# A fused vision, text and mixture-of-experts layer on one core: another order at the seam between attention and experts, and another order of the setup

## The chip, the cores and the metric

The kernel runs on one core of a Trainium2 chip. The metric is the device time of one execution in microseconds (us), median over runs. The profiled execution is one more run, with its own time.

## The reference, cut to what matters

```python
h = concat([patch_embed(x) + pos, txt_embed(x_txt)], axis=1)   # 64 images x 229 rows x 128
h = h + gau(layernorm(h))      # gated attention: silu(xn @ uv_w), squared-relu scores, u * (kernel @ v) @ o_w
t = layernorm(h)
shared = sum over 2 experts of gelu(t @ sw1 + sb1) @ sw2, + sb2.sum(0)
logits = t @ gate_w.T + gate_b ; top 2 of 8 experts, softmax weights
h = h + shared + sum over the two chosen experts of weight * (gelu(t @ rw1 + rb1) @ rw2 + rb2)
```

The text embedding of a token is the sum of three table rows; their indices are hashes of the token and of its one to three predecessors, modulo 25000.

## The kernel before

**Stages.** The 64 images are worked on in 32 pairs. First comes attention for all pairs. Then the shared experts for `EARLY_PAIRS` = 18 pairs (the early pairs), while GpSimd scatters rows of the second choice into per-expert regions of a DRAM tensor, `slots_dram`. Then 122 tiles of 256 rows go through the routed experts. Last come the shared experts for the other 14 pairs (the late pairs), while the routed results are read back from `y_dram`, summed, weighted, added to `acc` and stored.

**Attention as a software pipeline.** Each engine runs its own program. `steps(eng, step, ...)` calls `step(i, ...)` for i from -3 to 35; in step i an engine handles parts of pairs i+3 (patch embedding), i+2 (first norm), i+1 (projection, scores), i (attention output, second norm) and i-1 (transposes of the normed rows `x2_columns`, router logits). Steps 8 to 23 are a hardware loop, the rest is unrolled. The order in a step is written by hand. Near the end, parts drop out, so a step has less work between a producer and its consumer. `between` calls part of the shared experts' work for pairs 0 and 1 after steps 31 and 32.

**The front.** VectorE (`vector`) first clears the eight PSUM banks (L514) and `hn` (L515), waits for the position table, and then works out the hashes (L525 to L551). GpSimd waits for them, copies the group's three indices (`hash_now`, L401), gathers the table rows with three indirect DMAs (L406, L411) and adds them (L419, L421). The transposed sum goes into `hT`, and only then can the first pair's rows be made (`to_rows`, L899). SyncE issues the direct loads: pair 0's image, the patch weights, the positions, ten loads of weights, four of the output biases `b2_in`, and then pair 1's image. In GpSimd's step, `sum_text` (which waits for a gather) stands ahead of `front_powers` (L473), which VectorE needs for the first norm. After GpSimd's step -2 stands `sum_biases`: five operations (L445 to L453) that make the 16-bit high and low parts of the output biases.

**The seam.** After attention ScalarE computes exp of the router scores, waits until VectorE has made the tags of the second choice (`tag_2nd`), and then tags the rows of each pair (`tag_rows`, L1403): pairs 0 and 1 before early pair 2, and pairs 2i-2 and 2i-1 inside early pair i. It can tag a pair only after SyncE has loaded its rows (`load_rows`, L1281), and GpSimd scatters them afterwards (L1352). SyncE's queue has, ahead of `load_rows(0)`:

```python
sp.wait_ge(filled, 2)
sp.dma_start(slots_dram[SPARE:SPARE + TILE, :]..., fill[:, :, :]).then_inc(fill_out, 16)
```

and `filled` is raised by two memsets that stand in GpSimd's queue behind all first-choice scatters (L436). For an early pair, TensorE does eight `up` products (L1098 to L1100, three matmuls each) and, after every second one, one quarter of the `down` product of the pair before (L1128 to L1134). ScalarE's gelu (L1106) reads the `up` banks; VectorE splits the result into two 16-bit parts (L1115, L1117) and adds `down` to `acc` (L1142). Inside `up_free`, `up` f of pair k waits for gelu number 8k+f-3. Pairs 2 to 17 are a loop of two pairs a turn on TensorE.

**Into the tiles and the end.** SyncE issues the two loads for the late pairs, which wait for all early `up` products, then waits for all scatters, then loads tiles (L1295). TensorE does `down` of the last early pair, transposes tiles 0 and 1 (L1643), and starts (L1655). In the late pairs `combined(k)` spreads 31 of the 32 image pairs to be combined over late pairs 2 and up.

## Time and profile before

| | us |
|---|---|
| median of 3 runs | 1488.55 (1488.40 to 1493.88) |
| profiled execution: own time | 1490.24 |
| profiled execution: span | 1488.2 |
| TensorE busy | 1277.7 (86%) |
| VectorE busy | 996.9 (67%) |
| GpSimd busy | 895.4 (60%) |
| ScalarE busy | 814.0 (55%) |
| mean granted TensorE clock | 0.966 of full |

The span runs from the first to the last instruction; the own time is the device time of the same execution, 2.04 us more. Busy shares are means over stages that have different limits, so a stage has to be read on its own.

### The profile page before, as it was taken

The numbers are of one execution on the slowest core, as the hardware profiler recorded it, in microseconds if no ns is written. First come the engines' busy times: TensorE is split into PE (matmuls) and PEld (weight loads), VectorE is DVE, ScalarE is ACT, GpSimd is POOL, SyncE is SP. The second block draws the span as 40 slices with busy tenths as digits, with TensorE's granted clock in tenths as the row PEclk, the third lists the DMA queues.
The fourth block names the chain that finished last, engine by engine and source line by source line (L and its number), as shares of the span: only waits on it lengthen the run. The fifth ranks groups of instructions, "written<-read, shape, count | busy, mean of one in ns | idle before, by whom it ended". The sixth has DMA issues, their size and how long they took to land.

```text
span 1488.2 us, 39374 instructions
## 1 busy us (share of the span) xinstructions
PE 1277.7 (86%) x11910; PEld 1025.2 (69%) x11911; DVE 996.9 (67%) x2603; ACT 814.0 (55%) x1966; POOL 895.4 (60%) x852
## 2 busy tenths in 40 slices
PE   4899998999999987588888888888888888879998
PEld 2777777777777775456666677776777776767776
DVE  4787777778777875366555565565665565658887
ACT  2565655656565654333334365566656666556665
POOL 3547666667676655667676255566555566565654
PEclk8999999999999998799999999999999999999999
DMA  5233433333333212334332222222222222217997
GB/s 151 89 99 122 126 108 107 105 121 122 113 110 107 95 62 72 86 89 112 103 94 81 55 68 65 68 68 65 68 65 64 67 67 66 68 47 141 182 187 153
DMA packets 136928, 142.64 MB, mean 96 GB/s; under 512 B 21342, under 2 KB 116189, under 8 KB 136824
## 3 DMA queue, kind: packets, MB, share of 16 engines
q1 hardware_dynamic: 95800, 93.91, 21.9%
q0 software_dynamic: 36992, 40.97, 11.7%
q10 hardware_dynamic: 4032, 6.57, 1.6%
q8 instruction: 41, 0.67, 0.2%
q14 instruction: 63, 0.52, 0.1%
HBM read 86.38 MB, written 55.96 MB: 96 GB/s over the span
## 4 chain that ended last, share of the span: by engine, by line
PE 51%; issue 16%; DVE 11%; ACT 7%; POOL 6%; another core or an unknown queue 4%; DMA 2%; ACTq 1%; DVEq 0%; SPq 0%; POOLq 0%
PE bank L1655 3%; PE bank L1134 3%; ACT gel_all L1449 3%; PE bank L1133 3%; PE bank L1132 3%; PE bank L1657 3%; POOL slots_dram L436 3%; PE bank L887 3%; PE bank L989 3%; PE bank L1656 3%; PE bank L1678 3%; PE bank L1100 3%; PE bank L1001 2%; PE bank L1677 2%
## 5 line engine op out<-in xcount | busy, mean ns | idle before, releaser
L1363 POOL DMA_INDIRECT y_dram<-y_sb,y_row x244 | 286.5, 1174 | 219.5 <-ACT y_sb L1440 105.6
L1449 ACT ACTIVATE gel_all<-bank,b 128x256 f32<-128x256 f32 x488 | 196.3, 488 | 112.9 <-remote 70.7
L1106 ACT ACTIVATE gel_all<-bank,b 128x458 f32<-128x458 f32 x256 | 155.6, 640 | 180.3 <-PE bank L1100 103.4
L1573 DVE CAST hid_all<-gel_all 128x1024 f16<-128x1024 f32 x122 | 88.8, 728 | 189.1 <-ACT gel_all L1449 176.5
L1134 PE MATMUL bank<-w_hi,hid_all 128*117 128x128 f16 (+1 forms) x1024 | 189.3, 225 | 8.6 <-issue 8.6
L1133 PE MATMUL bank<-w_lo,hid_all 128*117 128x128 f16 (+1 forms) x1024 | 189.5, 226 | 6.6 <-issue 6.6
L1132 PE MATMUL bank<-w_hi,hid_all 128*117 128x128 f16 (+1 forms) x1024 | 189.1, 225 | 3.6 <-issue 3.5
L1655 PE MATMUL bank<-xT_r,w_hi 128*128 128x256 f16 x488 | 135.1, 277 | 61.0 <-issue 29.0
L1352 POOL DMA_INDIRECT slots_dram<-row_bufs,slot_2nd x128 | 148.8, 1162 | 61.9 <-issue 36.9
L1676 PE MATMUL bank<-w_hi,hid_all 128*128 x976 | 176.6, 222 | 2.2 <-issue 2.2
L1677 PE MATMUL bank<-w_lo,hid_all 128*128 x976 | 173.9, 221 | 3.6 <-issue 3.5
L1678 PE MATMUL bank<-w_hi,hid_all 128*128 x976 | 173.8, 221 | 2.5 <-issue 1.5
L1115 DVE CAST hid_all<-gel_all 128x916 f16<-128x916 f32 x128 | 84.3, 659 | 119.4 <-ACT gel_all L1106 100.1
L436 POOL DMA_INDIRECT slots_dram<-row_bufs,slot_1st x128 | 133.9, 1046 | 45.6 <-issue 37.3
L1575 DVE TENSOR_TENSOR hid_all<-gel_all,hid_all 128x1024 f16<-128x1024 f32 x122 | 149.5, 1226 | 4.2
L1132 PEld LDWEIGHTS bank<-w_hi,hid_all 128*117 128x117 f16 (+1 forms) x1024 | 140.5, 137 | 16.4 <-issue 11.0
L1133 PEld LDWEIGHTS bank<-w_lo,hid_all 128*117 128x117 f16 (+1 forms) x1024 | 140.8, 137 | 7.0 <-issue 6.9
L1117 DVE TENSOR_TENSOR hid_all<-gel_all,hid_all 128x916 f16<-128x916 f32 x128 | 142.4, 1113 | 4.4
L1134 PEld LDWEIGHTS bank<-w_hi,hid_all 128*117 128x117 f16 (+1 forms) x1024 | 140.8, 138 | 6.0 <-issue 6.0
L1657 PE MATMUL bank<-xT_r,w_lo 128*128 128x256 f16 x488 | 134.7, 276 | 4.4 <-issue 4.1
L1656 PE MATMUL bank<-xT_r,w_hi 128*128 128x256 f16 x488 | 134.5, 276 | 3.5 <-issue 3.5
L1440 ACT ACTIVATE y_sb<-bank,rows_r 128x128 f32<-128x128 f32 x244 | 78.7, 387 | 80.1 <-remote 49.9
(179 smaller groups left out, 3346.6 us busy)
## 6 DMA issues: line engine op xcount, KB each, us to landing
xin<-in_xmain SPq DMA_DIRECT2D x32, 771.8 KB
rows_r<-slots_dram SPq DMA_DIRECT2D x122, 130.0 KB
x2r_dram<-row_bufs SPq DMA_DIRECT2D x32, 260.0 KB, 2.6
row_bufs<-x2r_dram SPq DMA_DIRECT2D x32, 260.0 KB
x2t_dram<-x2T SPq DMA_DIRECT2D x32, 229.0 KB, 3.0
x_cols<-x2t_dram ACTq DMA_DIRECT2D x28, 229.0 KB, 4.2
wstage<-in_ffn_w SPq DMA_DIRECT2D x32, 160.0 KB
xin<-in_xrest SPq DMA_DIRECT2D x32, 128.6 KB
```

Of the source, the lines that this page charges most:

```text
L436: pool.indirect_dma_start(out=slots_dram, in_=rows_1st[0:m, buf, c, :], in_offset=None, out_offset=bass.IndirectOffsetOnAxis(ap=slot_1st[0 ...
L1132: pe.matmul(dst, hi, self.w_hi[:, w], start=False, stop=False)
L1133: pe.matmul(dst, hi, self.w_lo[:, w], start=False, stop=False)
L1134: last = pe.matmul(dst, lo, self.w_hi[:, w], start=False, stop=f == self.NG - 1)
L1363: pool.indirect_dma_start(out=y_dram, in_=y_sb[:, s, c, :], in_offset=None, out_offset=bass.IndirectOffsetOnAxis(ap=y_row[:, s, c:c + 1], ...
L1449: act.activation(gel[:, s8 % 2, f, :], up_bank[s8 % 2][half][:, (f % 2) * TILE:(f % 2 + 1) * TILE], ACT.Gelu, bias=b1[:, bass.ds((e + SHAR ...
L1655: pe.matmul(dst, hi, xT[:, s8 % 4, 0, :], start=True, stop=False)
L1656: pe.matmul(dst, hi, xT[:, s8 % 4, 1, :], start=False, stop=False)
L1657: last = pe.matmul(dst, lo, xT[:, s8 % 4, 0, :], start=False, stop=True)
L1676: pe.matmul(part, h_hi, w2_hi, start=False, stop=False)
L1677: pe.matmul(part, h_hi, w2_lo, start=False, stop=False)
L1678: last = pe.matmul(part, h_lo, w2_hi, start=False, stop=f == NF - 1 and c == TILE_CH - 1)
```

## The change

At the front: VectorE clears only three banks before the hashes, the other five after them; `hn` is no longer cleared; TensorE waits for three banks, and for all at its first `uv`. The load of pair 1's image moves ahead of the ten weight loads, the loads of the first two expert weight blocks ahead of the bias loads. `sum_text` moves behind `front_powers`. `uvw_low` moves from before VectorE's steps into step -3. The bias area becomes two rows of 128 partitions, its clearing moves behind GpSimd's constants, and each of the five parts of `sum_biases` gets a step of its own, 2 to 6.

At the seam: from step 29 on (`drains`), `x2_columns` on TensorE stands behind `project(i, 0)`, and `columns_hi` on ScalarE behind two `uv` parts. Step 31 and what follows are written out: the eight `up` products of pair 0 and the first two of pair 1 are spread over the gaps of attention's last pair, with the gelus and splits to match; pair 0's wait for weight blocks goes from 32 to 20. The rows of pairs 0 to 3 are loaded ahead of the wait for the fill. Only pair 0 is tagged before early pair 2; pair 1 is tagged in pair 2, pair 2 in pair 3, and pairs 2i-5 and 2i-4 in pair i. The clearing of `scratch` (then 4096 columns, now 5120) moves behind all second-choice scatters. `EARLY_PAIRS` becomes 19; pair 18 stands behind the loop. Tile loads 0 to 7 go ahead of the late pairs' loads, and tiles 0 and 1 are transposed between the two halves of the last early `down`.

```diff
-EARLY_PAIRS = 18
+EARLY_PAIRS = 19
@@ SyncE, attention
+            load_x(1, 1)
             sp.wait_ge(zeroed, 1)
...
-            load_x(1, 1)
             load_w(0, 0)
             load_w(1, 1)
+            sp.wait_ge(b2_zeroed, 1)
@@ GpSimd, attention
-            pool.memset(b2_in[:, 0:B2_COLS], 0.0).then_inc(b2_zeroed, 1)
...
+            pool.memset(b2_space[:, 0:2 * B2_COLS], 0.0).then_inc(b2_zeroed, 1)
...
-                if last_ahead:
-                    sum_text(j + 2)
                 if exists(i):
                     mid_powers(i)
                 if exists(i + 3):
                     front_powers(i + 3, 1 - p)
-                if isinstance(i, int) and i == -2:
-                    sum_biases()
+                if last_ahead:
+                    sum_text(j + 2)
+                if isinstance(i, int) and 2 <= i < 2 + B2_STEPS:
+                    sum_biases(i - 2)
@@ VectorE, attention
-            for b in range(8):
+            for b in range(FIRST_BANKS):        # 3; banks 3 to 7 after the hashes
                 own.did(dve.memset(bank[b][:, :], 0.0))
-            own.did(dve.memset(hn[:, :, :, :], 0.0))
...
+            b = PAIRS - 1
+            gate(b, 0, 1)
+            gate(b, 1, 1)
+            top(b - 1, 0)
+            slots(GROUPS - 2, 0, 16 * (b - 3))
+            middle(b)
+            mid_variance(b)
+            between(dve, 0)
+            mid_shift(b)
+            between(dve, 1)
+            top(b, 1)
+            choose(GROUPS - 1)
+            between(dve, 2)
+            slots(GROUPS - 1, 1, 16 * (b - 3))
+            between(dve, 3)
@@ ScalarE, attention
+            second_norm(b - 1, (b - 1) % ROW_BUFS)
+            columns_hi(b - 1, 0)
+            weights_hi(b, 1)
+            between(act, 0)
+            second_norm(b, b % ROW_BUFS)
+            columns_hi(b, 1)
+            between(act, 1)
@@ TensorE, attention
+                if exists(i - 1) and drains(i):
+                    x2_columns(i - 1, (q - 1) % 4)
...
+            av(b, 0)
+            av(b, 1)
+            between(pe, 0)
+            x2_columns(b - 1, (b - 1) % ROW_BUFS)
+            project(b, 0)
+            project(b, 1)
+            rank(GROUPS - 2)
+            logits(b - 1)
+            between(pe, 1)
+            x2_columns(b, b % ROW_BUFS)
+            between(pe, 2)
+            logits(b)
+            between(pe, 3)
+            rank(GROUPS - 1)
+            between(pe, 4)
@@ SyncE, experts
-            sp.wait_ge(filled, 2)
-            sp.dma_start(slots_dram[SPARE:SPARE + TILE, :]..., fill[:, :, :]).then_inc(fill_out, 16)
             for i in range(PAIRS):
                 load_rows(i)
+                if i == ROWS_BUFS - 1:
+                    sp.wait_ge(filled, 2)
+                    sp.dma_start(slots_dram[SPARE:SPARE + TILE, :]..., fill[:, :, :]).then_inc(fill_out, 16)
...
             for t in range(TILES):
                 load_tile(t)
+                if t == TILE_BUFS - 1:
+                    sp.wait_ge(early.up_done, NG * EARLY_PAIRS)
+                    late.load(sp, 0, 0)
+                    late.load(sp, 1, 1)
@@ ScalarE, experts
+                half = {2: (None, 1), 3: (None, 2)}.get(i, (2 * i - 5, 2 * i - 4))
                 for f in range(NG):
                     early.gelu(act, i, f)
-                    if f == 2:
-                        tag_rows(2 * i - 2, (2 * q + 2) % ROWS_BUFS)
-                    if f == 6:
-                        tag_rows(2 * i - 1, (2 * q + 3) % ROWS_BUFS)
+                    n = half[f // 4] if f % 4 == 2 else None
+                    if n is not None and n < PAIRS:
+                        tag_rows(n, n % ROWS_BUFS)
@@ TensorE, experts
+            if part < 3:
+                for f in (range(0, 3), range(3, 6), range(6, NG))[part]:
                     early.up(pe, 0, 0, f)
+            for f in range(0, 2) if part == 3 else range(2, NG):
+                if f == 2:
+                    pe.wait_ge(done.b2_up, B2_STEPS)
+                    early.down(pe, 0, 0, 0)
+                early.up(pe, 1, 1, f)
+                if f > 2 and f % 2 == 1:
+                    early.down(pe, 0, 0, f // 2)
...
-            for c in range(4):
-                early.down(pe, EARLY_PAIRS - 1, 1, c)
+            for c in range(2):
+                early.down(pe, EARLY_PAIRS - 1, (EARLY_PAIRS - 1) % 2, c)
             for t in range(AHEAD):
                 transposes(t, t)
+            for c in range(2, 4):
+                early.down(pe, EARLY_PAIRS - 1, (EARLY_PAIRS - 1) % 2, c)
```

## Rows read from the trace of the kernel before

**Rows 1.** Windows: stretch, length, busy time (instructions) by engine, clock, DMA share, GB/s.
```profile
120.00:560.00 440.00, 404.37 (x2569) 323.80 (x2568) 342.23 (x1374) 258.83 (x553) 289.76 (x304) 0.99 0.34 106
621.10:835.90 214.80, 183.81 (x1923) 134.69 (x1924) 132.22 (x184) 79.26 (x157) 146.71 (x126) 0.93 0.34 93
1358.00:1474.00 116.00, 111.72 (x1317) 85.70 (x1316) 96.59 (x133) 81.72 (x197) 65.40 (x52) 0.99 0.93 183
```

**Rows 2.** DMA busy tenths, 0 to 40 us, one digit a microsecond.
```profile
DMA  0077899979267999998810000220005688510066
```

**Rows 3.** Timeline of the front: start, length, engine, line, operation, [idle before <- what ended it].
```profile
1.24 1.16 POOL L369 MEMSET acc<- 64x1280 f32 x1
...
8.94 0.19 DVE L525 CAST tsh<-tshi 128x64 f32<-128x64 int32 x1
...
11.39 0.21 DVE L551 TENSOR_TENSOR hashes<-hsh,hq 128x48 uint32<-128x48 f32 x1
...
11.76 0.19 POOL L401 COPY hash_now<-hashes 128x3 uint32<-128x3 uint32 x1 [6.98 <-DVE hashes L551]
...
15.73 0.95 POOL L411 DMA_INDIRECT emb<-in_emb,hash_now  x1 [0.30 <-issue]
21.66 0.46 POOL L419 TENSOR_TENSOR esum<-emb 128x128 f32<-128x128 f32 x1 [4.97 <-DMA emb<-in_emb,hash_now]
...
35.95 0.67 POOL L419 TENSOR_TENSOR esum<-emb 128x128 f32<-128x128 f32 x1 [5.80 <-DMA emb<-in_emb,hash_now]
...
37.12 1.66 POOL L473 TENSOR_TENSOR rstd<-var,powers 128x8 f32<-128x8 f32 x1
```

**Rows 4.** Timeline beside the bias sums, and L592 one step later.
```profile
39.01 2.52 DVE L592 TENSOR_SCALAR xn<-hn,mv,scl 128x128 f32<-128x128 f32 x4
...
42.73 2.63 POOL L453 TENSOR_TENSOR b<-acc 32x1152 f16<-32x1152 f32 x1
...
46.55 0.74 PE L964 MATMUL bank<-xnT,uvw 128*128 128x458 f16 x3 [2.59 <-DVE xnT L556]
...
54.47 1.12 DVE L592 TENSOR_SCALAR xn<-hn,mv,scl 128x128 f32<-128x128 f32 x4
```

**Rows 5.** Timeline of TensorE in steps 29 and 30: the transposes of the rows.
```profile
537.17 1.03 PE L906 MATMUL bank<-ident,row_bufs 117*128 117x117 f32 x4 [3.41 <-ACT row_bufs L828]
...
554.50 0.62 PE L906 MATMUL bank<-ident,row_bufs 117*128 117x117 f32 x4 [2.20 <-ACT row_bufs L828]
```

**Rows 6.** Timelines of the seam, by engine.
```profile
582.49 1.64 ACT L828 ACTIVATE row_bufs<-acc,shift,rstd 128x128 f32<-128x128 f32 x4
...
613.56 0.39 SPq L1312 DMA_DIRECT2D slots_dram<-fill  x1
...
617.92 0.21 ACT L1403 ACTIVATE row_bufs<-tag_2nd 128x8 f32<-128x8 f32 x1 [13.49 <-DMA row_bufs<-x2r_dram]
...
619.09 1.28 ACT L1106 ACT_TABLE_LOAD   x1
...
621.08 0.56 PE L1098 MATMUL bank<-x_cols,w_hi 128*128 128x458 f16 x1 [15.82 <-ACT gel_all L1106]
```

**Rows 7.** Timelines at the start of the tiles: last scatter, first tile product.
```profile
826.93 0.94 POOL L1352 DMA_INDIRECT slots_dram<-row_bufs,slot_2nd  x1 [0.30 <-issue]
...
845.11 0.28 PE L1655 MATMUL bank<-xT_r,w_hi 128*128 128x256 f16 x1 [1.41 <-DVE xT_r L1580]
```

**Rows 8.** ScalarE queue, one load per pair: early pairs, then late pairs.
```profile
648.00 0.33 ACTq L1089 DMA_DIRECT2D x_cols<-x2t_dram  x1
...
659.62 0.34 ACTq L1089 DMA_DIRECT2D x_cols<-x2t_dram  x1
...
806.62 0.34 ACTq L1089 DMA_DIRECT2D x_cols<-x2t_dram  x1
...
1330.37 0.34 ACTq L1089 DMA_DIRECT2D x_cols<-x2t_dram  x1
...
1454.85 0.34 ACTq L1089 DMA_DIRECT2D x_cols<-x2t_dram  x1
```

More of the change, by code:

```diff
@@ L302, in reaches, with drains, steps @@
             return not isinstance(n, int) or n >= k
-        def steps(eng, step, between=None):
+        def drains(i):
+            return isinstance(i, int) and i + 3 >= PAIRS
+        def steps(eng, step, end=PAIRS + 4):
             lo, hi = 8, PAIRS - 8
@@ L311, in steps @@
                     step(4 * j + q, q % 2, 2 * j + q // 2, q)
-            for i in range(hi, PAIRS + 4):
+            for i in range(hi, end):
                 step(i, i % 2, i // 2, i % 4)
-                if between is not None and i >= PAIRS - 2:
-                    between(eng, i)
         def sync(sp, between):
@@ L1265, in tiles, with sync_between @@
                 step(t, t % 8, t // 4)
-        def sync_between(sp, i):
-            if i == PAIRS - 2:
-                for k in range(2):
-                    sp.wait_ge(done.t_out[k], 16)
-                    early.load(sp, k, k)
+        def sync_between(sp):
+            for k in range(2):
+                sp.wait_ge(done.t_out[k], 16)
+                early.load(sp, k, k)
         def sync(sp):
@@ L1379, in gpsimd, with scalar_between @@
                 sum_y(i)
-        def scalar_between(act, i):
-            if i == PAIRS - 1:
+        def scalar_between(act, part):
+            if part == 0:
                 act.wait_ge(done.w_late, 16)
-                for f in range(NG):
+                for f in range(4):
+                    early.gelu(act, 0, f)
+            else:
+                for f in range(4, NG):
                     early.gelu(act, 0, f)
@@ L1499, in vector_pair, with vector_between @@
             early.accumulate(dve, i - 1, 1)
-        def vector_between(dve, i):
-            if i == PAIRS - 1:
-                for j in range(NJ):
-                    early.split(dve, 0, 0, j)
-            if i == PAIRS:
-                vector_pair(dve, 1, 1)
+        def vector_between(dve, part):
+            early.split(dve, 0, 0, part)
         def vector(dve):
@@ L1516, in pair @@
                 vector_pair(dve, i, parity)
+            for j in range(2):
+                early.split(dve, 1, 1, j)
             dve.wait_ge(done.top_kept, PAIRS)
```

151 lines of the change are left out of this document (83 added, 68 removed).

## The prediction

> **What bounds the kernel now.** I read the windows first. In attention's middle TensorE is busy 404.37 of 440 us and no other engine over 78% [rows 1]: a part of attention is worth something only where TensorE waits for it. The early pairs (621 to 836) are looser, 183.81 of 214.80, and the late ones (1358 to 1474) tight: TensorE 111.72 of 116, with the DMA engines at 0.93. Then I read the timelines where TensorE stands still. There are two large places and a few small ones. At the front, nothing can start on the first pair's rows until the text gather lands [rows 3]. At the seam TensorE stands 15.82 us [rows 6]. The small ones are steps 29 and 30 [rows 5], the start of the tiles [rows 7] and the bias sums [rows 4]. The change touches all of them, so I add them one by one. All sums are made against the profiled execution, span 1488.2, own time 1490.24; the median is 1488.55, 1.7 below it.
>
> **Front, the hashes.** The hash chain runs from 8.94 to 11.60, so it takes 2.66 us [rows 3]. Ahead of it there remain three bank clearings instead of eight and `hn`, and the token load that SyncE issues first. An estimate of its start is 3.1: the cleared banks shrink to three eighths, and the small token load is the first that SyncE issues, before 1 us. So the hashes are there at 5.8, 5.8 earlier. GpSimd was idle 6.98 before its copy at 11.76, so it was ready at 4.78; without the early clearing (1.16 for 1280 columns) and with the later one (2560 columns, 2.3 at that pace) it is ready at 5.9. The copy moves from 11.76 to about 6.0. The third gather was issued at 15.73 and would be at 10.0; it landed for the sum at 21.66, 5 after the end of its issue. That was just when the DMA engines ran dry (digit 0 from 21) [rows 2]. What decides is whether a gather waits for all direct loads queued before it. Those up to the gather (pair 0, weights, pair 1) are over 3 MB and at the pace of the digits done by about 14 to 15; pair 2's image follows behind patches of pair 0 as before. I take a landing at 15.7: **-6.0**. Bounds: -1.5 if it lands with the last load of the burst near 20, -7.5 if it needs 3.5 us from its issue. Pair 1's image ahead of the weights delays the weights by some 3 us, to about 14; their first reader is ScalarE's `uvw16`, which has to be ready by about 17, so this hides; without that cover it would cost at most 3. `uvw_low` in step -3 lies in the wait for the gather too.
>
> The DMA page of the Trainium skill (DMA: Bandwidth & Descriptors, Queues, rings and completion order) says that each DMA engine takes turns between the queues that have work, packet by packet. By that a gather would not wait for the loads queued before it; the trace shows a landing only as the burst ends, at 21 before the change, and by the page's rule the front would give up to 1.5 us more.
>
> **Front, first norm and bias sums.** `front_powers` ran at 37.12, behind the text sum that waited for a gather until 35.95 [rows 3]. Then the bias sums ran on GpSimd until 45.36 (42.73 plus 2.63), and VectorE's `xn` beside them took 2.52 instead of 1.12 [rows 4]. TensorE's next projection, 46.55, had waited 2.59 for VectorE. With both moved, the wait of 2.59 goes, and `xn` 1.4 earlier lets the product before it start earlier: I take **-3.8**, with bounds -2.6 (only the visible wait) and -5. Given back: the same five sums now run on all 128 partitions in steps 2 to 6, at most 2.6 each. GpSimd has 290 of 440 busy [rows 1], about a third of a step of 15 us free, so their own time hides; beside them VectorE may lose up to 1.4 a step, and it has 22% free. I take **+1** (0 to 3; without any cover five times 2.6, 13).
>
> **Steps 29 and 30.** TensorE waits 3.41 and 2.20 for normed rows before `x2_columns` [rows 5]. Moving it behind `project` does not remove this whole: the next `qk` needs the `gate` that VectorE does right after, at about the same time. What moves into the gap is one `uv` product and the transposes themselves: **-2** (0 to -4). The price of a second delay is `logits`, which still has its place behind both.
>
> **The seam.** ScalarE waited 13.49 for the rows of pair 0, until 617.92, tagged two pairs, loaded its table (1.28) and began the gelu that frees TensorE at 621.08 [rows 6]. The rows came late only since `load_rows` stood behind the fill (613.56). Ahead of it, rows 0 need only pair 28's scatter and the store, both over by about 590. So ScalarE goes on at 617.92 - 13.49 = 604.43 plus some 0.5 for the tags: one tag 0.2, table 1.28, gelu 0.6, TensorE at 607.1, **-14.0**. That is a bound from this chain alone. The reordering of step 31 lets pair 0's eight `up` products and the second norm of pair 31 (582.49 before, by my count 578.4) go earlier. But `down` of pair 0 needs the last split, which VectorE now does behind top, choose and slots: I count 591 for its start, as before. So of this only about **-1.5** is left, beside the tags that follow the last gelu (0 to -4; +1.5 if TensorE restarts at the lower clock). The seam in all: -15.5, after the -2 above.
>
> The second tag goes out of the chain, and GpSimd's scatters of the second choice start about 17 us sooner, by the same chain. They end at 827.87 [rows 7]; the new last tag is in pair 18 after its third gelu. I count it at 819, its scatter over at 826 and the tile loads landed at 830, when TensorE still has `down` of pair 17 and half that of pair 18. Slack is about 2 us; the clearing of `scratch` is behind it and ahead of the first y scatter, 25 us away.
>
> **Start of the tiles.** The first tile's product waited 1.41 for VectorE after the transposes, and about as much for ScalarE before that [rows 7]. With half a `down` (2.8) between, both hide: **-2** (0 to -3).
>
> **19 early pairs.** A pair moves from late to early. An undisturbed early pair takes 659.62 - 648.00 = 11.6; the mean over 12 is (806.62 - 648.00) / 12 = 13.2. A late pair takes (1454.85 - 1330.37) / 11 = 11.3 [rows 8]. Pair 18 stands behind the loop and most scatters; I take 12. Late then has 13 pairs and the same 32 combinations, 2.91 a pair instead of 2.67. DMA at 0.93 times 2.91 / 2.67 is 1.01 [rows 1]: just full. I take 8 of the 11.3 as won: 12 - 8 = **+4** (+0.5 if late stays on TensorE, +12 if DMA sets its length).
>
> The page Runtime: NRT & Kernel Launch (Instruction fetch mechanics) of the Trainium skill says that a taken branch out of the fetched window makes the engine wait for its program. The alternation of short and long early pairs in the loop agrees (11.6 beside the mean 13.2), and by it pair 18, being straight code, would take 11.6 and the sum would be 0.4 lower.
>
> **Sum.** -6.0 - 3.8 + 1 - 2 - 15.5 - 2 + 4 = -24.3. 1490.24 - 24.3 = 1465.9 for an execution like the profiled one; for the median 1488.55 - 24.3 = 1464.2. I say **1465**. Its own range by the bounds, taken as independent, is 1458 to 1472.
>
> **Rivals.**
> *The late pairs are held by DMA.* The DMA share of 0.93 speaks for it, that single windows with TensorE busy 96% went along with it speaks against. The late pair is then given back: 8 more, 1473.
> *The gather lands with the burst.* The load pattern of rows 2 for it, the smaller queue ahead of it against. The hashes give 1.5 instead of 6: 1469.5; with DMA-held late pairs too, 1478.
> *The seam's wait only changes its name:* the tag waits for rows behind the first-choice scatters, or the last `down` of pair 0 starts several us later as VectorE does choose and slots first. Against it: rows 0 need only pair 28. It would leave 8 of the 15.5: 1473.
> *Slower than before.* The early pairs pay for the position of the code: 13.2 on average against 11.6 undisturbed, where nothing but "issue" precedes TensorE. If the shifted code made the loop's pairs lose 1.6 more each, 16 pairs give back 25.6, and the whole gain is gone: 1491. The point from which it decides is 1.5 us a pair. Nothing in the trace says that it grows; nothing says that it can't.
>
> **Chances.** As forecast 0.55; late pairs on DMA 0.15; gather with the burst, alone or with it, 0.13; seam's wait renamed 0.08; slower or no gain 0.05; better than forecast (pairs of the loop less disturbed) 0.04. Within 0.5% (7.4 us, about what a measurement of this kernel can tell from no change) is reached only if several fail together or the last rival comes half: 0.04; slower 0.02; faster 0.94. For eight in ten I take 1457 to 1476.
>
> **What would show it.** Right: text sum at about 15.7; `xn` of pair 1 at 1.1 to 1.2; no wait of TensorE over 3 us between 590 and 620 less the front's 9; its `up` of pair 2 number 4 about 26 us earlier than 621; second-choice scatters over before the last early `down`; tiles start near 828; late pairs at about 11.7. Wrong: a text sum near 20; ScalarE's tag still behind a DMA; tile loads that land after TensorE is ready; late pairs over 12 us with ScalarE waiting for `scratch`. The prediction fails most simply by a stage that runs on at its own pace, late pairs first.

## Result and the profile after

The changed kernel is slower: 1503.16 us median (1488.59 to 1507.91, 13 runs) against 1487.26 (13 runs of the kernel before beside them), ratio 1.0094 with a 95% interval of 1.0067 to 1.0121. Forecast were 1465 and a range of 1457 to 1476. Its profiled execution took 1499.17 (span 1497.1), 8.9 more than the profiled one of the kernel before, so the trace shows some two thirds of the 14 us that the ratio stands for. How far single traces of the same code differ is seen in attention: at the milestone of step 22 that is used below, five kernels with one and the same text of attention stand at -2.1, -3.0, -5.5, -7.3 and -7.6 us (e4, e5, e8, e9, e2).

**The front gave 6 of the 9.8 us forecast.** These rows of the kernel after answer to [rows 3, 4]: one operation of the hash chain, the text sum of group 0, `xn` of pair 1, and TensorE's projection of pair 1.

```profile
3.61 1.91 DVE L536 TENSOR_SCALAR hq<-hsh 128x48 f32<-128x48 f32 x1
...
16.64 0.73 POOL L427 TENSOR_TENSOR esum<-emb 128x128 f32<-128x128 f32 x1 [4.35 <-DMA emb<-in_emb,hash_now]
...
34.61 1.11 DVE L604 TENSOR_SCALAR xn<-hn,mv,scl 128x128 f32<-128x128 f32 x4
...
40.34 0.76 PE L1008 MATMUL bank<-xnT,uvw 128*128 128x458 f16 x3
```

The sum comes 5.0 earlier (21.66), `xn` takes 1.11 and not 2.52, the projection comes 6.2 earlier (46.55).

**Then attention loses it all, and more.** ScalarE copies a block of the FFN weights once a step (`w_hi`, L842 before, L873 after), which makes a good milestone. Difference of its start, after less before: step 3 -6.0; step 7 -0.1; step 8 -0.1; step 12 +4.0; step 16 +7.4; step 20 +11.7; step 22 +14.2; step 31 +14.8. There are two slopes: 5.9 us over steps 4 to 7, and 14.3 in the loop, steps 8 to 22. Compare one step of the loop in both traces. First the kernel before, GpSimd and then TensorE's transpose of the text:

```profile
295.38 0.79 POOL L426 TENSOR_TENSOR w_lo<-wstage,w_hi 128x320 f32 x1 [1.53 <-ACT w_hi L842]
296.13 0.46 POOL L419 TENSOR_TENSOR esum<-emb 128x128 f32<-128x128 f32 x1
296.67 0.46 POOL L421 TENSOR_TENSOR esum<-esum,emb 128x128 f32<-128x128 f32 x1
298.56 1.05 POOL L479 TENSOR_TENSOR rstd<-var,powers 128x4 f32<-128x4 f32 x1 [1.44 <-DVE var L652]
300.11 2.11 POOL L473 TENSOR_TENSOR rstd<-var,powers 128x8 f32<-128x8 f32 x1 [0.50 <-DVE var L599]
302.38 0.27 PE L875 MATMUL bank<-ident,esum 128*128 128x128 f32 x1
```

and the kernel after:

```profile
304.10 1.05 POOL L488 TENSOR_TENSOR rstd<-var,powers 128x4 f32<-128x4 f32 x1 [2.39 <-DVE var L664]
305.64 2.11 POOL L482 TENSOR_TENSOR rstd<-var,powers 128x8 f32<-128x8 f32 x1 [0.49 <-DVE var L611]
307.72 0.45 POOL L427 TENSOR_TENSOR esum<-emb 128x128 f32<-128x128 f32 x1
308.25 0.45 POOL L429 TENSOR_TENSOR esum<-esum,emb 128x128 f32<-128x128 f32 x1
308.83 0.32 PE L917 MATMUL bank<-ident,esum 128*128 128x128 f32 x1 [0.77 <-POOL esum L429]
319.09 0.75 PE L1008 MATMUL bank<-xnT,uvw 128*128 128x458 f16 x3 [1.50 <-ACT v_sb L838]
```

Before, the sum was ready at 297.1, and TensorE took it at 302.38 without a wait. Note where it stood: right ahead of GpSimd's wait for a variance, which had 1.44 us left (2.39 with the sum gone from there, in the kernel after), so it cost nothing. Now it stands behind both powers, 3.16 us of work that itself waits for VectorE, and TensorE waits 0.77 for its end at 308.70. From 192 to 432 us TensorE is busy 209.86 us and no longer 220.28. These are two of its waits in that stretch in the kernel after (waiting engine and line, what it waited for: total us, times, longest):

```profile
PE bank L1008 <- ACT v_sb L838: 11.8, 10, 1.5
...
PE bank L917 <- POOL esum L429: 5.0, 7, 0.8
```

and two of the kernel before, in which no wait for `esum` stands:

```profile
PE bank L989 <- ACT v_sb L807: 4.1, 6, 0.7
...
PE bank L964 <- ACT v_sb L807: 2.7, 4, 1.2
```

Seven waits of 0.7 us are 5.0, half of the 10.4 that TensorE is busy less. The other half is spread over its other waits: those for ScalarE's `v_sb` come to 11.8 in place of 6.8 (2.7 and 4.1), those for `row_bufs` to 4.7 in place of 3.1. No single one of them is the follow-up of the late sum: in e1_sum_first below, where the loop loses nothing, the waits for `v_sb` still come to 9.8.

**The seam and after it.** Rows that answer to [rows 6], in the kernel after:

```profile
593.21 1.65 ACT L859 ACTIVATE row_bufs<-acc,shift,rstd 128x128 f32<-128x128 f32 x4 [4.93 <-DVE shift L670]
...
627.06 0.21 ACT L1468 ACTIVATE row_bufs<-tag_2nd 128x8 f32<-128x8 f32 x1 [0.48 <-DVE tag_2nd L1583]
```

The rows are loaded from 600.01, and tag 0 waits for them no more. It comes 9.1 later than before (617.92), in a trace that was 14.8 late at step 31, so the seam gives 5.7 there, and 6.7 at the load for pair 4 (635.18 against 627.12). At the load for pair 5 (646.63 against 648.00) it gives 16.2. TensorE stands at new places, without anything that the profile can name:

```profile
615.84 0.26 PE L1196 MATMUL bank<-w_hi,hid_all 128*117 128x128 f16 x1 [0.48 <-issue]
617.27 0.22 PE L1195 MATMUL bank<-w_lo,hid_all 128*117 128x128 f16 x1 [1.10 <-issue]
618.69 0.22 PE L1196 MATMUL bank<-w_hi,hid_all 128*117 128x128 f16 x1 [1.04 <-issue]
620.12 0.27 PE L1194 MATMUL bank<-w_hi,hid_all 128*117 128x128 f16 x1 [1.04 <-issue]
```

In steps 29 and 30 the wait before the transposes ([rows 5], 3.41 and 2.20) has moved to the `qk` behind them:

```profile
553.35 1.00 PE L1023 MATMUL bank<-qk_sb 128*117 128x229 f32 x4 [3.10 <-DVE uav L646]
569.54 1.00 PE L1023 MATMUL bank<-qk_sb 128*117 128x229 f32 x4 [2.19 <-DVE uav L646]
```

The start of the tiles, to set beside [rows 7]: the last scatter of the second choice, the transposes, which now wait for the tile's rows, and the first tile's product, now without a wait of its own, 11.1 later than before.

```profile
845.02 0.94 POOL L1413 DMA_INDIRECT slots_dram<-row_bufs,slot_2nd  x1 [0.30 <-issue]
...
850.49 0.44 PE L1713 MATMUL bank<-ident,rows_r 128*128 128x128 f32 x2 [2.44 <-DMA rows_r<-slots_dram]
...
856.23 0.28 PE L1725 MATMUL bank<-xT_r,w_hi 128*128 128x256 f16 x1
```

A window in the late pairs, as the third of [rows 1] (stretch, length, busy time of each engine, clock, DMA share, GB/s): TensorE 91% busy and no longer 96%, DMA 0.96 and no longer 0.93.

```profile
1373.00:1485.00 112.00, 102.14 (x1174) 77.47 (x1172) 87.69 (x120) 75.33 (x185) 65.40 (x54) 0.97 0.96 185
```

ScalarE's loads, as in [rows 8], give the length of a pair. The first of these is the load for pair 4, the second that for pair 18, then the first and the last late ones:

```profile
635.18 0.33 ACTq L1151 DMA_DIRECT2D x_cols<-x2t_dram  x1
...
818.15 0.33 ACTq L1151 DMA_DIRECT2D x_cols<-x2t_dram  x1
...
1342.44 0.35 ACTq L1151 DMA_DIRECT2D x_cols<-x2t_dram  x1
...
1465.53 0.34 ACTq L1151 DMA_DIRECT2D x_cols<-x2t_dram  x1
```

Early pairs: 182.97 / 14 = 13.1 (the kernel before, from its load for pair 4 at 627.12 to that for pair 17 at 806.62: 13.8). All of that difference is one interval: from the load for pair 4 to that for pair 5 the kernel before takes 20.9 us and this one 11.5; behind it both take 13.2 a pair. Late pairs: 123.09 / 10 = 12.3 (11.3). From the first late load to the end are 154.7 us with 13 late pairs, and were 157.8 with 14.

### The profile page after: what moved, and what is told of

Read it like the earlier page. It is cut to its first block, busy times and chain, and to the rows that moved or that the text cites. A ratio compares the mean times of both kernels' runs of the same rounds, so it can differ in the third digit from the quotient of the medians.

```text
span 1497.1 us, 39375 instructions
## 1 busy us (share of the span) xinstructions
PE 1281.2 (86%) x11910; PEld 1026.0 (69%) x11911; DVE 994.0 (66%) x2602; ACT 812.9 (54%) x1966; POOL 889.2 (59%) x852
## 3 DMA queue, kind: packets, MB, share of 16 engines
q0 software_dynamic: 36992, 40.97, 11.6%
## 4 chain that ended last, share of the span: by engine, by line
PE 41%; issue 19%; DVE 11%; ACT 8%; another core or an unknown queue 8%; POOL 7%; DMA 3%; ACTq 1%; DVEq 0%; SPq 0%; POOLq 0%
ACT gel_all L1508 3%; PE bank L1727 3%; PE bank L1725 3%; PE bank L1194 2%; PE bank L1196 2%; PE bank L1195 2%; PE bank L1726 2%; DMA scratch<-y_dram 2%; PE bank L1750 2%; PE bank L1162 2%; PE bank L1008 2%; PE bank L1023 2%; PE bank L929 2%; POOL slots_dram L444 2%
## 5 line engine op out<-in xcount | busy, mean ns | idle before, releaser
L1424 POOL DMA_INDIRECT y_dram<-y_sb,y_row x244 | 280.9, 1151 | 213.3 <-ACT y_sb L1499 125.7
L1413 POOL DMA_INDIRECT slots_dram<-row_bufs,slot_2nd x128 | 152.0, 1187 | 74.4 <-issue 37.7
L1725 PE MATMUL bank<-xT_r,w_hi 128*128 128x256 f16 x488 | 134.8, 276 | 58.2 <-issue 20.9
L444 POOL DMA_INDIRECT slots_dram<-row_bufs,slot_1st x128 | 130.8, 1022 | 40.1 <-issue 40.1
L1194 PEld LDWEIGHTS bank<-w_hi,hid_all 128*117 128x117 f16 (+1 forms) x1024 | 139.8, 136 | 16.4 <-issue 10.7
```

The source lines that it names most:

```text
L444: pool.indirect_dma_start(out=slots_dram, in_=rows_1st[0:m, buf, c, :], in_offset=None, out_offset=bass.IndirectOffsetOnAxis(ap=slot_1st[0 ...
L1194: pe.matmul(dst, hi, self.w_hi[:, w], start=False, stop=False)
L1424: pool.indirect_dma_start(out=y_dram, in_=y_sb[:, s, c, :], in_offset=None, out_offset=bass.IndirectOffsetOnAxis(ap=y_row[:, s, c:c + 1], ...
L1725: pe.matmul(dst, hi, xT[:, s8 % 4, 0, :], start=True, stop=False)
```

## The experiments

All ratios are to the kernel before on the same chip. The runs stand in four groups, each with a chip of its own. On the chips of the last two groups the kernel before itself takes 1474 and 1476 us, so only ratios are compared between groups.

### First group: where attention's time went

**e1_sum_first.** The changed kernel, with GpSimd's text sum ahead of the powers again in all steps but -2.

```
+ late_sum = isinstance(i, int) and i == -2
+ if last_ahead and not late_sum:
+     sum_text(j + 2)
  if exists(i):
      mid_powers(i)
  if exists(i + 3):
      front_powers(i + 3, 1 - p)
- if last_ahead:
+ if last_ahead and late_sum:
      sum_text(j + 2)
```

> The changed kernel with one thing undone: in every step of attention but step -2, GpSimd's sum of the text embeddings stands ahead of the two powers again, as in the kernel before. Theory A (the order): of the +20.4 us that the changed kernel loses between step 3 and step 23, the loop's steps 8 to 23 lose +14.3 (from -0.1 at step 8 to +14.2 at step 22, in the steps with text), because TensorE's transpose of the text waits 0.8 to 1.0 us for the sum; with the order undone the loop loses nothing, the weights' copy of step 22 starts at 0 to +1 against the kernel before instead of +14.2, and about 14 us of it reach the end: 1484 to 1491 us against 1503. Rival B (the loop's code lies elsewhere in memory, or its instructions are fetched later): the order changes nothing, step 22 stays at +14, and the time at 1500 to 1505. Rival C (the moved reorder of the bias sums alone slowed the loop): the same as B.

Measured: ratio 0.9971 (0.9945 to 0.9997), span 1479.8. Step 22 of the kernel before, of the kernel after and of this one:

```profile
432.18 0.46 ACT L842 ACTIVATE w_hi<-wstage 128x320 f32 x1
```

```profile
446.37 0.47 ACT L873 ACTIVATE w_hi<-wstage 128x320 f32 x1
```

```profile
432.11 0.47 ACT L876 ACTIVATE w_hi<-wstage 128x320 f32 x1
```

The 14.2 are gone, the span is 17.3 shorter than the changed kernel's 1497.1, and the ratio falls from 1.0094 by 1.2 points, 18 us. Theory A holds. In steps 4 to 7 this kernel still loses 5.8.

**e3_before_sum_last.** The kernel before, with that one part of the change.

```
- if last_ahead:
-     sum_text(j + 2)
  if exists(i):
      mid_powers(i)
  if exists(i + 3):
      front_powers(i + 3, 1 - p)
+ if last_ahead:
+     sum_text(j + 2)
```

> The kernel before with one part of the change alone: the text's sum behind the two powers in all steps of attention. Theory A: the loss of the loop is this part alone, so step 22 starts at +14 or later, and the time is 1487 + 14 to 20 = 1501 to 1507 us. Rivals B and C (code placement, bias sums): no difference, 1485 to 1490.

Measured: ratio 1.0143 (1.0105 to 1.0181), 21 us slower. It is behind the kernel before by 0.6 at step 3, 3.7 at step 7 and 8, and 18.1 at step 22, whose copy is this row:

```profile
450.28 0.47 ACT L842 ACTIVATE w_hi<-wstage 128x320 f32 x1
```

and its own view of waits (192 to 432 us) has the wait of TensorE that the kernel before lacks:

```profile
PE bank L875 <- POOL esum L421: 4.5, 7, 0.8
```

Steps 8 to 22 lose 14.4 here and 14.3 in the changed kernel. Undone, the order gives this back; done alone, it costs this. The two runs leave nothing of the loop's loss to the code's place or to the bias sums. In steps 4 to 7 the order alone loses 3.1 here, but undone in e1_sum_first it gave nothing back there; how it and the bias sums add in those steps is open.

**e2_bias_in_gap.** e1_sum_first, and the five bias sums put where GpSimd waits for ScalarE.

```
- if isinstance(i, int) and 2 <= i < 2 + B2_STEPS:
-     sum_biases(i - 2)
+ if isinstance(i, int) and 0 <= i <= 3:          # ahead of split_w(i, p)
+     for n in ((0, 1), (2,), (3,), (4,))[i]:
+         sum_biases(n)
```

> As e1_sum_first, and besides, the five bias sums moved from the end of steps 2 to 6 into steps 0 to 3, right ahead of GpSimd's subtraction of the FFN weights, where it stands idle 10.7, 6.7, 6.0 and 4.7 us in the changed kernel. Theory A (the bias sums of 0.7 to 2.4 us at the end of a step delay the gather and the split of x2's columns of the next step, and cost most of the +5.9 us of steps 4 to 7): step 7 starts at -6 against the kernel before instead of -0.1, and the time is 3 to 6 us under e1_sum_first's. Rival (those steps lose their time to the order of the text sum, which e1_sum_first already undid): both are the same within 1 us.

Measured: ratio 0.9921 (0.9882 to 0.9959), 0.5 points under e1_sum_first with intervals that touch; the single traces don't show it (spans 1480.3 and 1479.8). The milestones do. Between steps 3 and 7 e1_sum_first loses 5.8 against the kernel before, this kernel 0.5. The first row shows a sum at its old place, in e1_sum_first: 2.36 us at the end of a step, with the next step's gather, split and powers queued behind it.

```profile
146.54 2.36 POOL L462 TENSOR_TENSOR acc<-acc 128x1152 f16<-128x1152 f32 x1
```

The next two are the same sum here, 2.77 us of it, and what is left of the wait that it lies in: 3.31, where the changed kernel had 6.03.

```profile
79.87 2.77 POOL L462 TENSOR_TENSOR acc<-acc 128x1152 f16<-128x1152 f32 x1
85.94 0.79 POOL L434 TENSOR_TENSOR w_lo<-wstage,w_hi 128x320 f16<-128x320 f32 x1 [3.31 <-ACT w_hi L877]
```

So the bias sums cost 5.3 more at the end of a step than in the gap. What they cost in the gap is little: four more kernels with the same attention (e4, e5, e8, e9) go from -0.6 to +1.6 over these steps.

**e4_pairs_18.** e2_bias_in_gap with 18 early pairs.

```
- EARLY_PAIRS = 19
+ EARLY_PAIRS = 18
- half = {2: (None, 1), 3: (None, 2)}.get(i, (2 * i - 5, 2 * i - 4))
+ half = {2: (None, 1)}.get(i, (2 * i - 4, 2 * i - 3))
```

> As e2_bias_in_gap with 18 early pairs instead of 19 (the 31 later tags then go two to a pair from pair 2 on, since the last stood in pair 18). Theory P (an added early pair costs its 12.2 us and the late phase, bound by TensorE, gives back one late pair of 11 to 12): the same as e2_bias_in_gap within 2 us. Rival (the late phase is held by the DMAs of the combine, which stay the same): 18 pairs are 8 to 12 us faster than 19.

Measured: ratio 0.9878 (0.9844 to 0.9912), span 1470.5. It lies 0.43 points under e2_bias_in_gap, less than either interval is wide, so it was measured again (e13_pairs_19).

### Second group: the seam, part by part

**e5_rows_behind_fill.** e4_pairs_18 with the rows' load behind the fill, as in the kernel before.

```
+ sp.wait_ge(filled, 2)
+ sp.dma_start(slots_dram[SPARE:SPARE + TILE, :]..., fill[:, :, :]).then_inc(fill_out, 16)
  for i in range(PAIRS):
      load_rows(i)
-     if i == ROWS_BUFS - 1:
-         sp.wait_ge(filled, 2)
-         sp.dma_start(slots_dram[SPARE:SPARE + TILE, :]..., fill[:, :, :]).then_inc(fill_out, 16)
```

> As e4_pairs_18 (1472.6 us), with one part of the seam undone: SyncE again waits for the fill's memset before it loads the first rows of the second scatter. Theory S (the rows' early load is what brings tag 0 forward; in the kernel before, the tag waited 13.49 us for them): the rows now land behind the fill, tag 0 comes at 612 to 617 instead of 603.9, and the time rises by 6 to 12 us, to 1479 to 1485. Rival F (the rows' load, 4 x 260 KB, fills the DMA engines at 590 to 604 us and holds up TensorE's instruction fetch; pairs 0 and 1 take 12.1 us from down 0 to the last GELU here, 8.5 us in the kernel before): without it these 3.6 us come back, and the rise is only 3 to 8.

Measured: ratio 0.9899 (0.9881 to 0.9917), 0.2 points over e4_pairs_18 with intervals that overlap, and the same span, 1470.5. Theory S is refuted. Tag 0 comes at 607.97, and not for its rows:

```profile
607.97 0.21 ACT L1471 ACTIVATE row_bufs<-tag_2nd 128x8 f32<-128x8 f32 x1 [0.48 <-DVE tag_2nd L1586]
```

The fill itself went out at 600.65, 13 earlier than in [rows 6]. Attention is 3.7 ahead at step 31; the other 9 come with the reordered step, behind which GpSimd ends its first scatters earlier. TensorE's stops put down to "issue" are here too (595.85, 597.29, 598.73, 600.15, 601.59), before the first row is loaded at 601.15. So the burst of rows doesn't make them, which refutes rival F as well.

**e6_rows_ahead_alone.** The kernel before, with this part alone (the reverse of the diff above).

> The kernel before with one part of the change alone: the first four rows of the second scatter loaded ahead of the fill. The prediction gave the whole chain (rows, tag, first pair) 14.0 us. Theory S: tag 0 waits for its rows no more, comes at about 605 instead of 617.9, and up to 12 us reach the end (1475 to 1480). Rival R (the rows still wait for the last first scatters, which GpSimd issues up to 605 us, and for 260 KB loads): they land near 612, tag 0 with them, and the gain is 3 to 6 us (1481 to 1485).

Measured: ratio 0.9991 (0.9969 to 1.0013). No gain, although tag 0 did come at 608.90, 9 earlier (12 against its own step 31), for `tag_2nd` and not for rows. The loads of ScalarE's queue for pairs 4, 5 and 6 show where it went:

```profile
621.23 0.34 ACTq L1089 DMA_DIRECT2D x_cols<-x2t_dram  x1
...
638.78 0.33 ACTq L1089 DMA_DIRECT2D x_cols<-x2t_dram  x1
...
662.07 0.33 ACTq L1089 DMA_DIRECT2D x_cols<-x2t_dram  x1
```

They stand 17.5 and 23.3 us apart; in the kernel before it is 20.9 and 11.6, so that the last of them is 2.5 later than there, and was 5.9 earlier at the first. In the second interval TensorE stops again and again for "issue" and its clock goes down with it. These are two windows of 5 us, TensorE busy 2.29 and 2.39 of 5, clock 0.84 and 0.50:

```profile
645.00:650.00 5.00, 2.29 (x12) 1.08 (x10) 2.33 (x6) 0.64 (x1) 4.09 (x4) 0.84 0.35 101
650.00:655.00 5.00, 2.39 (x16) 1.92 (x15) 0.00 (x0) 0.00 (x0) 3.78 (x5) 0.50 0.38 101
```

**e7_front_alone.** The kernel before with the changed front, the bias sums in the gap, and the seam of before.

> The kernel before with the changed front alone (hashes first, first norm early, bias sums in their new form, in the idle gaps of steps 0 to 3 as in e2_bias_in_gap, text sums first as in the kernel before); seam, order of the tags and 18 early pairs as before. It is e4_pairs_18 without its seam. Theory A: attention 4 to 6.5 us earlier from step 0 to the end of the loop, and all of it reaches the end: 1481 to 1484. The seam then is worth the rest of e4_pairs_18's 18 us: 10 to 13. Rival: the front's lead is lost at the seam, where the rows set the end: 1485 to 1488.

Measured: ratio 0.9955 (0.993 to 0.9981), 6.7 us. Attention runs 6.6 ahead at step 3 and 8.6 at step 31. The front reaches the end.

**e8_one_row_ahead.** e4_pairs_18, with three of the four row loads held until tag 0 is set.

```
  for i in range(PAIRS):
+     if i == 1:
+         sp.wait_ge(tagged, 1)
      load_rows(i)
```

> As e4_pairs_18, but only the first of the four row buffers is loaded ahead; the other three wait until tag 0 is set, so 260 KB and not 1040 KB cross the DMA engines while pairs 0 and 1 are computed. Theory F (the burst of rows starves TensorE's instruction fetch at the seam): from down 0 to the last GELU of pair 1 8.5 to 10 us instead of 12.1, tag 0 at 600 to 602, time 2 to 4 us under 1472.6. Rival (the stalls come from new straight code, whatever the DMAs do): the same 12 us, and the time the same or up to 3 us over, as row 1 is loaded later.

Measured: ratio 0.991 (0.9878 to 0.9942), tag 0 at 604.28, and ScalarE still stands 6.13 before 598.4, for something that its trace doesn't name. Theory F is refuted: as e5 showed, it is not the rows.

### Third group: tags, and the text sum in a gap

**e9_tags_ahead.** e4_pairs_18 with the tags as before: two ahead of pair 2, then two in each pair.

```
- half = {2: (None, 1)}.get(i, (2 * i - 4, 2 * i - 3))
+ half = (2 * i - 2, 2 * i - 1)
  tag_rows(0, 0)
+ tag_rows(1, 1)
```

> As e4_pairs_18, with the tags again as in the kernel before: two ahead of pair 2, then two in each pair, so that the last stands in pair 16 and not in pair 17. Theory T (at 18 early pairs the tiles start when the second scatter has ended, 817.85 us, and not when the early pairs have: from the load for pair 17 to tile 0 are 50.2 us here, 43.1 in the kernel before): the last scatter comes 5 to 10 us earlier and tile 0 with it, and the time falls by 3 to 8 us. Rival (GpSimd needs 6.4 us for the four scatters of a pair of images, 32 x 6.4 = 205 us whatever the tags do, and early pairs held by their tags grow longer): the same as e4_pairs_18 within 2 us.

**e11_sum_in_gap.** e4_pairs_18 with the text sum ahead of `split_w`, in the gap that the bias sums use.

> As e4_pairs_18, with GpSimd's text sum moved the other way: ahead of its subtraction of the FFN weights, where it waits 1.2 to 1.6 us in most steps. Theory A' (GpSimd's order in a step sets the step's length through the powers behind the sum, 0.9 us in each of the 12 steps with text): these steps get up to 0.9 us shorter, attention ends 3 to 9 us earlier, 1464 to 1470 us. Rival (the sum now waits for its gather, issued just ahead, and pushes the subtraction and the powers back; or TensorE and not GpSimd bounds these steps): the same or up to 5 us slower.

**e12_both.** The two together.

> e9_tags_ahead and e11_sum_in_gap together. Theory: the two act in different stages, so their differences to e4_pairs_18 add. Rival: what attention gains, the second scatter or the seam takes back.

Measured: e9_tags_ahead 0.9935 (0.9904 to 0.9965), e11_sum_in_gap 0.9873 (0.9837 to 0.991), e12_both 0.9939 (0.9905 to 0.9973). The text sum in the gap changes nothing that shows (0.9878 without), so theory A' fell. The tags one pair earlier cost 0.6 points instead of winning some, so theory T fell, and the rival's "same within 2 us" with it. What T said of the scatters did come: the last ended at 808.28, 10.5 earlier than in e4_pairs_18, and the first tile's product came 3.4 earlier. (The expectation gave 50.2 and 43.1 us from the load for pair 17 to that product; by the traces it is 45.6 and 38.5, with the same difference.)

The early pairs tell where the time went, but only one place in them. From the load for pair 4 to the last one, they take 13.7 to 14.6 us each on the mean with the tags ahead (before, e3, e6, e7, e9, e12, e15), and 13.1 to 13.5 with the changed kernel's later tags (after, e1, e2, e4, e5, e8, e11, e13, e14). The two sets don't overlap. Leave out the first interval, from the load for pair 4 to that for pair 5, and nothing is left of it: 13.2 to 13.5 in all of them but e6 (14.4). The first interval takes 18.8 to 22.6 us with the tags ahead (17.5 in e6) and 10.7 to 13.9 with the later ones. These windows are that interval and then the twelve pairs behind it, in e9_tags_ahead and in e14_best_again:

```profile
608.89:628.15 19.26, 12.83 (x101) 8.44 (x100) 9.72 (x12) 5.05 (x11) 12.82 (x13) 0.73 0.37 95
628.15:788.41 160.26, 139.26 (x1491) 102.49 (x1489) 99.41 (x143) 59.79 (x121) 111.47 (x97) 0.94 0.37 100
```

```profile
603.24:613.97 10.73, 10.44 (x128) 7.97 (x126) 10.16 (x14) 4.64 (x11) 8.45 (x7) 1.00 0.45 111
613.97:772.94 158.97, 138.56 (x1494) 102.51 (x1492) 98.05 (x140) 59.63 (x120) 112.55 (x98) 0.95 0.38 102
```

8.5 us lie in the first interval, and 1.3 in all twelve others. TensorE's stops of 0.35 us and more for "issue" say the same. In that interval there are 6 to 10 of them with the tags ahead (before, e3, e7, e9, e12, e15), at a granted clock of 0.61 to 0.84, and not one in any of the nine kernels with the later tags. Why tags a pair earlier bring them on there was not settled.

### Fourth group: the pair and the seam again, on one chip

**e13_pairs_19** is e11_sum_in_gap with 19 early pairs, **e14_best_again** is e11_sum_in_gap itself, **e15_old_seam** has the old seam, tags and tile start.

> e11_sum_in_gap with 19 early pairs and the changed kernel's tags (from pair 2 f 6 on, one pair later than with 18). Theory P (the late phase is held by the combine's transfers: its length from the first late load to the end was 157.9 us with 18 and with 19 early pairs in two traces, 154.7 in two others): the added pair costs 12 us less the 0 to 3 us of the late phase and less the 5 us by which 18 pairs wait for the second scatter: 3 to 8 us slower than e14_best_again, 0.2 to 0.55%. Rival (the late phase gives back a whole late pair): the same or faster.

> The text of e11_sum_in_gap once more, as the anchor of this call. Ratio to the kernel before 0.985 to 0.991.

> e14_best_again with the kernel before's seam, tags and tile start (18 early pairs): front, bias sums in the gaps and text sum in the gap stay. Theory S: the seam as a whole is worth 8 to 12 us (0.55 to 0.8%), not the predicted 17.5, so the ratio to the kernel before is 0.7 points above e14_best_again's. Rival (a seam that starts its tags 14 us earlier gives them all at the end): 1.0 to 1.2 points.

Measured: 0.9927 (0.9902 to 0.9951), 0.987 (0.9841 to 0.9898), 0.9947 (0.992 to 0.9973); medians 1464.85, 1454.89, 1468.81. e14_best_again repeats e11_sum_in_gap within 0.03 points.

The 19th early pair costs 0.57 points, 8.4 us; the two intervals leave room for 3 to 14, and the two profiled executions differ by 2.9. A window of late pairs with 19 early ones, and the same with 18:

```profile
1325.00:1440.00 115.00, 104.94 (x1228) 79.64 (x1226) 91.31 (x126) 78.61 (x195) 66.69 (x54) 0.99 0.96 187
```

```profile
1325.00:1440.00 115.00, 110.48 (x1298) 84.40 (x1295) 96.78 (x133) 81.84 (x196) 65.27 (x54) 0.99 0.94 183
```

With 13 late pairs TensorE does 70 matmuls fewer in the same 115 us and the DMA engines stand at 0.96. The waits of ScalarE for the routed results, from 1300 to 1452 us, again with 19 and then with 18 early pairs:

```profile
ACT scratch L1541 <- DMA scratch<-y_dram: 28.2, 17, 3.3
```

```profile
ACT scratch L1541 <- DMA scratch<-y_dram: 15.0, 9, 5.8
```

So the transfers of the combination set more of the pace. The late stage gives back next to nothing for its missing pair: from its first load to the end it takes 154.6 us here and 156.8 with 18.

The old seam costs 0.77 points, 11.4 us, as theory S said; the rival's 1.0 points lie within what the two intervals leave open. At the load for pair 4 e14_best_again leads e15_old_seam by 13.4, at that for pair 5 by 23.1 (the first interval again), at that for pair 17 by 23.4, and at the first tile's product by 12.7. 10.7 are lost at the start of the tiles. This is the transpose ahead of that product in e14_best_again:

```profile
810.40 0.69 PE L1717 MATMUL bank<-ident,rows_r 128*128 128x128 f32 x2 [5.87 <-DMA rows_r<-slots_dram]
```

TensorE is done with the early pairs and waits for tile rows, which wait for the second scatter. That ended at 806.03, having begun at 596.91: 209 us for 32 pairs of images, 6.5 each, on GpSimd. It takes about as long in every kernel here, 209 to 223 us (209.4 in the kernel before, 218.4 in the changed one).

## Why the prediction was wrong

**The step that failed: "First norm and bias sums".** It priced `front_powers` ahead of the text sum at the one place where the sum had waited for its gather, step -2. The same edit holds in every step with text. There the order was already right: the sum lay ahead of a wait that had 1.4 us left, and TensorE's transpose needed it. Nothing in the sum of terms stood for the 14 other steps with text, eight of them in the loop. It cost 14.3 us in the loop, shown from both sides (e1 without, e3 alone: 14.4). The rows for it were in the trace before, at any step: the gap of 1.44 ahead of L479, and the transpose at 302.38 only 5.2 behind the sum, with 3.16 us of powers and their wait to be put between. By these rows the powers end at 302.22 and the sum, 1.0 long, at 303.2, which is 0.8 too late: an estimate of 7 us for the loop's eight steps with text, half of what was measured.

**The same step, bias sums: +1, with a range of 0 to 3.** Measured +5.3 (e2 against e1, in single traces; 7 us by the ratios, with intervals that touch). GpSimd had time to spare, as said, but not at the end of a step. What counted was what stood behind the sums in its queue, not its busy share of a third free. It lies outside the range that I took and under the uncovered 13 that I named.

**First norm, -3.8.** Hardly seen. The whole front is worth 4.2 to 7.2 at step 3 over the kernels that keep it (6.0 after), where -6.0 and -3.8 were forecast together. The wait of 2.59 did go, but the projection came just 6.2 earlier with a sum that came 5.0 earlier, which leaves 1.2 for the norm.

**Hashes, -6.0.** Near: the text sum came at 16.64, 5.0 earlier, for a forecast of 15.7. The hashes were there at 7.2 and not at 5.8. One operation of the chain took 1.91 us (0.19 before) beside the GpSimd clearing of 2560 columns, which ran from 3.25 to 5.47, and which the forecast had moved there without asking what ran beside it. The gather landed ahead of the end of the burst (the DMA share is 0.87, 0.85 and 0.49 in the three microseconds from 16 on, then 0), though the loads of pair 2's image, issued behind it at 13.07, can be what was left. It was not as fast as the bound. By the DMA page of the Trainium skill (DMA: Bandwidth & Descriptors, Queues, rings and completion order) a gather would not wait for loads ahead of it in another queue. GpSimd's wait for the landing was 4.35 us and 4.97 before, which doesn't decide that.

**Steps 29 and 30, -2.** The wait was renamed to `qk`, as the text feared (3.10 and 2.19). Between step 28 and step 31 the changed kernel gains 1.1, and e1_sum_first, with the same code there, loses 0.4: no gain that shows.

**The seam, -15.5 with -14.0 for the rows, and tiles' start -2.** In the changed kernel's trace the seam gives 16.2 by the load for pair 5, near the forecast, and that is luck: it isn't made of the forecast parts. The rows' early load alone gives nothing that can be measured (e6), and undone it costs 0.2 points, within the intervals (e5). Fill and rows come forward with the reordered step by themselves. 9.4 of the 16.2 lie in the one interval between the loads for pairs 4 and 5, which is short in every kernel with the later tags; the sum had no term for it, and the mean of 13.2 that I read from [rows 8] begins behind it.

Of the seam's lead about half reaches the end in a kernel with 18 early pairs: 23.1 us at the load for pair 5, and 11.4 for seam, tags and tile start together (e15 against e14). What I had not followed to its end was GpSimd. I timed its last scatter, 826, by the last tag in pair 18. But its 32 pairs of scatters take 209 us and more from the first, so it is the last to be ready once the early pairs are faster. In the changed kernel too the rows of the first tile landed after TensorE was ready (the 2.44 at 850.49), the sign that I had named.

**19 early pairs, +4.** Measured +8.4 (e13 against e14), with room for 3 to 14. By its size this doesn't choose between +4 and the rival "late pairs held by DMA" (+12), but the signs are the rival's: late pairs took 12.3, not the forecast 11.7, with ScalarE waiting for `scratch`, and the late stage gave back 3.1 us (157.8 to 154.7) where 8 were counted on.

**The terms in one pair of traces.** The difference of the milestones, kernel after less kernel before, adds up to the 8.9 of the spans by itself:

| stretch | forecast | in the traces |
|---|---|---|
| front, to step 3 | -9.8 | -6.0 |
| bias sums, steps 4 to 7 | +1 | +5.9 |
| the loop's order, steps 8 to 22 | none | +14.3 |
| steps 23 to 31 | -2 | +0.6 |
| seam, to the load for pair 5 | -15.5 | -16.2 |
| to the load for pair 17 | none | -1.0 |
| 19th early pair, tiles' start, late pairs | +2 | +11.3 |
| sum | -24.3 | +8.9 |

Each line of it is one trace against one other, and has the scatter of single traces named above; the lines for the loop and the bias sums are those that runs with and without the edit bear out. The ratio says +14.0 with 4 either way. The slower rival that I named, code position in the early pairs, did not come: from pair 5 on they take 13.2 as before.

**The version to keep** is e14_best_again: the changed front and seam, 18 early pairs, text sum and bias sums in the gap ahead of `split_w`. It takes 0.987 of the kernel before's time (0.9841 to 0.9898), and by the ratios 2.2% less than the changed kernel. e4_pairs_18, with the text sum in its old place, is as fast within the noise.

## What to carry to other kernels

An edit of an engine's order inside a step function acts in every step. Price it in the steady step first, by the slack of each consumer there, and only then at the place it was made for. Work put on an engine "with a third of its time free" is free only in front of a wait of that engine, where the profile shows idle time; at the end of a step it delays everything queued behind. A stretch of waiting can vanish without a gain if the next stage has its own pace: look for the queue that takes longest from its first to its last instruction (here the scatters of 32 pairs, 6.5 us a pair) before adding up what the chain ahead of it gives.

## What the runs showed of the hardware

TensorE stops in straight code for nothing that the profile names, in steps of 1.43 us: 615.84, 617.27, 618.69, 620.12 in the kernel after, and likewise in e5 before any row is loaded. The Trainium skill (Runtime: NRT & Kernel Launch, Instruction fetch mechanics) says that sequential prefetch is hidden by the pace of issue and that a taken branch breaks it. Whether these stops are fetches no run here shows; if so, straight code isn't exempt.

What they go with is GpSimd's indirect DMAs (gathers and scatters). Count the stops of 0.35 us and more behind 60 us: in the sixteen traces they are 64 to 98 each, and every one has an indirect DMA within the 4 us before it. In the early pairs that says little, since 91% and more of all time is like that. The late pairs say more. The last indirect DMA of the kernel before ends at 1333.8 us, and in the 154 us that follow, with the same products on TensorE and the DMA engines at 0.83 to 0.95, there is no such stop. Nor is there one in any other trace from 4 us behind its last indirect DMA on, with 150 to 156 us left. That an indirect DMA is needed for a stop is what this suggests, and it isn't enough for one: attention has them ahead of some 65% of its time and 0 to 4 stops from 100 to 560 us. No run here has an early stage without scatters, so the cause stays open.

The granted clock was 1.00 from 650 to 660 us of the kernel before, where TensorE was busy 9.0 of 10 us, and 0.50 in the window of e6 where it was busy 2.39 of 5. At 0.50 (1.2 GHz, the lower of its two levels) matmuls of 458 columns start 0.38 us apart, as at 621.08, 621.44 and 621.82 behind the wait of 15.82 in the kernel before; at 1.00 they start 0.19 apart (655.69, 655.88, 656.08). Where the clock is down beside the stops, as in the window of e6, they cost more than their own length.
